# Fewer warm-up products, other orders in the opening stage, and three moved transposes in a transformer layer on eight cores

## The chip, the cores and the metric

The kernel runs on the 8 cores of one Trainium2 chip. Each core takes 16 of 128 graphs and shares nothing with the others. Its engines run side by side and meet through semaphores: TensorE (PE in the profile), VectorE (DVE), ScalarE (ACT), GpSimd (POOL) and SyncE (SP, which only issues loads and stores here). The metric is the time of the slowest core in microseconds (us).

## What is computed

One pre-norm transformer layer over 64-node graphs with an adjacency mask. Cut to what matters:

```python
def _layernorm(x, g, b, eps=1e-05):
    mu = jnp.mean(x, axis=-1, keepdims=True)
    var = jnp.var(x, axis=-1, keepdims=True)
    return (x - mu) * jax.lax.rsqrt(var + eps) * g + b
B, S, H = x.shape                      # 128, 64, 512
nx = _layernorm(x, ln1_g, ln1_b)
q = (nx @ Wq + bq).reshape(B, S, HEADS, HEAD_DIM)      # 8 heads of 64; k and v likewise
scores = jnp.einsum('bqhd,bkhd->bhqk', q, k) / np.sqrt(HEAD_DIM)
scores = jnp.where(adj_mask[:, None, :, :], scores, NEG)
attn = jax.nn.softmax(scores, axis=-1)
out = jnp.einsum('bhqk,bkhd->bqhd', attn, v).reshape(B, S, H)
x = x + out @ Wo + bo
nx = _layernorm(x, ln2_g, ln2_b)
return x + jax.nn.gelu(nx @ W1 + b1, approximate=False) @ W2 + b2      # W1: 512 x 2048
```

## The kernel before

A core has 1024 tokens: two tiles of 512, each of four sub-tiles of 128 rows, numbered 0 to 7. Norms are numbered `m`: 0 to 7 are the first norm of the eight sub-tiles, 8 to 15 the second. Every large product is made of three: each operand is split into a rounded part (`_hi`) and a remainder (`_lo`), and TensorE adds hi x lo, hi x hi and lo x hi (`three`, L824; `first_v`, L865, for the four V products of tile 0). So every weight chunk is cut twice: ScalarE writes `_hi` (`cut_hi`, L433), then GpSimd, or in two cases VectorE, writes `_lo` (`cut_lo`, L356 and L655).

A norm `m` takes, on VectorE, `row_stats` and `mean_and_variance`, on GpSimd `norm_power` (the power -1/2), and on VectorE `centre` and `normalise`, which leave `z`. TensorE then turns `z` by four transposes against `ident` (`turn`, L884), ScalarE takes the rounded part of the result (`out_zT`, L439) and VectorE the remainder (`lo_zT`, L650). For `m` from 12 to 15 VectorE turns `z` itself, by 16 block transposes each (its own `turn`, L639).

The order on each engine is written out by hand, and each engine works through its own list strictly. Four places matter here:

- **The opening (V stage).** SP loads x0, two chunks of Wv, x1, two more chunks, then x2, x3, Wq, Wk. TensorE multiplies `ident` by itself 9 times (`warm_up`, L989; the trace shows two instructions per product), spreads the scale and shift rows of the first norm over 128 partitions (`spread_ln1`, L981), warms up 8 times, turns sub-tile 0, warms up 5 times, and runs `first_v(0)` to `first_v(3)` of 12 products each; the turn of the next sub-tile stands before the seventh product. `centre(0)` waits for `spread_ln1`.
- **After it** come the four Q and four K units of tile 0 (12 products each); the first Q unit waits for `wq_lo` chunk by chunk.
- **Tile 1's projections, with tile 0's attention between them.** `turn(10)` stands before `project_out(3)`, which waits for `lo_o(3)` on VectorE.
- **The MLP of tile 0** (`hidden` with W1, `down` with W2, L947 and L964), while VectorE turns sub-tiles 4 to 7 for the second norm (`m` 12 to 15) between its `cut_h` steps, which make the operands of `down`.

Of the kernel before, what the change touches and what calls it, by code (L numbers as in the profile page):

```python
# [29 lines left out]
KC = DIM // P  # L30
# [3 lines left out]
SL = 4  # L34
TOK = SL * P
TILES = GRAPHS * NODES // TOK
SUBS = TILES * SL
# [6 lines left out]
STASH = 8  # L44
WARM_UP = (9, 8, 5)
RING = 8
# [8 lines left out]
def build_program():  # L55
# [27 lines left out]
    with ctx:  # L83
# [112 lines left out]
        zT_done = sem("zT_done")  # L196
        zT_hi_ready = sem("zT_hi_ready")
        zT_ready = sem("zT_ready")
# [52 lines left out]
        def turned_by_vector(m):  # L251

            return m >= SUBS + SL

# [21 lines left out]
        def _(sp):  # L276
# [3 lines left out]
            def load_wv(c):  # L280
                sp.dma_start(wv[2][:, c, :], chunked(Wv)[:, c, :]).then_inc(wv_loaded[c], 16)
# [10 lines left out]
            load_x(0)  # L292
            load_wv(0)
            load_wv(1)
            load_x(1)
            load_wv(2)
            load_wv(3)
            for n in range(2, SL):
# [44 lines left out]
        def _(pool):  # L343
# [33 lines left out]

            norm_power(0)
            norm_power(1)
            cut_lo(V_CHUNK)  # L380
            cut_lo(V_CHUNK + 2)
# [50 lines left out]
        def _(act):  # L432
# [73 lines left out]
            act.activation(table_probe[:, :], neg_half[:, :], ACT.Copy)  # L506
            cut_hi(V_CHUNK)
            out_zT(0)
            for c in range(1, KC):
                cut_hi(V_CHUNK + c)  # L510
            out_zT(1)
# [56 lines left out]
            for t in range(SL):  # L568
                n = SL + t
# [30 lines left out]
        def _(dve):  # L600
# [38 lines left out]
            def turn(m):  # L639

                dve.wait_ge(z_ready, m + 1)
                if m >= SUBS:
                    dve.wait_ge(zT_ready, m - SUBS + 1)
                source = z[:, m % 2, :].rearrange("p (c f) -> p c f", f=P)
                for a in range(0, P, 32):
                    for b in range(0, P, 32):
                        ins = dve.transpose(zT_rows[b:b + 32, m % SL, :, a:a + 32], source[a:a + 32, :, b:b + 32])  # L647
                ins.then_inc(zT_done, 1)
# [76 lines left out]
            row_stats(0)  # L725
            mean_and_variance(0)
            centre(0)
            normalise(0)
            row_stats(1)
            mean_and_variance(1)  # L730
            lo_zT(0)
            centre(1)
            cut_lo(V_CHUNK + 1)
            normalise(1)
            row_stats(2)
# [28 lines left out]
            for n in range(SL):  # L764
                if n < SL - 1:
                    apply_mask(n + 1)
                    shift(n + 1)
                lo_o(n)
                if n < SL - 1:
                    divide(n + 1)  # L770
                else:
                    lo_zT(SUBS + n - 1)
                residual(n)
                row_stats(SUBS + n)
                mean_and_variance(SUBS + n)
                centre(SUBS + n)
                if 0 < n < SL - 1:
                    lo_zT(SUBS + n - 1)
                normalise(SUBS + n)
# [20 lines left out]
            for t in range(SL):  # L800
                cut_h(2 + 2 * t)
                centre(SUBS + SL + t)
                normalise(SUBS + SL + t)
                cut_h(3 + 2 * t)
                turn(SUBS + SL + t)
            for q in range(2 + 2 * SL, FC - 5):
# [16 lines left out]
        def _(pe):  # L823
# [202 lines left out]
            transpose_probs(SL - 1)  # L1026
            unit(1, UNITS - 3, between=lambda: attend(SL - 1))
            turn(SUBS + SL - 2)
            project_out(SL - 1)
            unit(1, UNITS - 2)  # L1030
# [17 lines left out]
            for q in range(FC - STASH):  # L1048
                down(q)
                hidden(STASH + q)  # L1050
            for q in range(FC - STASH, FC - 2):
                down(q)
# [28 lines left out]
```

## Time and profile before

| | us |
|---|---|
| median of 3 runs | 312.88 |
| lowest and highest | 312.78, 313.34 |
| profiled execution, its time | 314.01 |
| its slowest core (3), first to last instruction | 312.5 |
| its quickest core (6) | 308.0 |

All rows below come from that one profiled execution, and from core 3 unless they name another. Its time lies 1.5 us above the span of core 3 and 1.1 us above the median of the runs. Times in rows count from the start of the core's span.

### The profile page before, as it was taken

To read this page: it belongs to the slowest core of one execution; us is meant where nothing else is said; L and a number is where in the kernel's file an instruction comes from. 1 tells how busy PE (TensorE), PEld (TensorE's weight loads), DVE (VectorE), ACT (ScalarE), POOL (GpSimd) and SP (SyncE) were. 2 spreads that over 40 slices of the span, in tenths; PEclk is the share of its full clock that TensorE was granted. 3 is DMA by queue.
4 is the path that set the end of the run, shared out by engine and by line. 5 is a ranking of instruction groups with operands and counts; after the bars stand their busy time and mean duration, and the time that the engine had idled before them with its cause. 6 is when DMAs were issued, how large, how long until landed. Compare 5 with 4: busy or idle time off the path is not lost.

```text
span 312.5 us, 5147 instructions; the slowest of 8 cores (308.0 to 312.5 us)
## 1 busy us (share of the span) xinstructions
PE 301.3 (96%) x1792; PEld 245.4 (79%) x1792; DVE 161.8 (52%) x308; ACT 93.0 (30%) x163; POOL 107.0 (34%) x94
## 2 busy tenths in 40 slices
PE   7979999999999999999999999999999999999994
PEld 5857788887876778777888888878888888888883
DVE  1585761446687553665589998964431212112123
ACT  2226435332345235556752213300101010100100
POOL 1345875893013516669099322700000000000000
PEclk9999999999999999999999999999999999999999
DMA  6999500000220095013290000000020000000003
GB/s 142 313 261 215 99 0 3 0 2 2 83 54 0 4 272 164 3 23 114 73 259 6 0 3 0 1 0 2 24 111 3 0 0 0 2 0 0 2 0 135
DMA packets 10302, 18.57 MB, mean 59 GB/s; under 512 B 1314, under 2 KB 1442, under 8 KB 10276
## 3 DMA queue, kind: packets, MB, share of 16 engines
q1 hardware_dynamic: 9840, 18.22, 20.7%
q8 instruction: 15, 0.25, 0.4%
q14 instruction: 11, 0.09, 0.1%
q10 hardware_dynamic: 436, 0.02, 0.1%
HBM read 16.14 MB, written 2.10 MB: 58 GB/s over the span
## 4 chain that ended last, share of the span: by engine, by line
PE 87%; DVE 6%; issue 4%; POOL 1%; ACT 1%; DVEq 0%; ACTq 0%; POOLq 0%
PE ps_unit L826 15%; PE ps_unit L828 14%; PE ps_unit L827 14%; PE ps_o L828 4%; PE ps_o L827 4%; PE ps_o L826 4%; PE ps_x L826 3%; PE ps_s L906 3%; PE ps_unit L992 3%; PE ps_x L828 2%; PE ps_x L827 2%; PE ps_s L826 2%; PE ps_s L828 2%; PE ps_pT L828 2%; PE ps_s L827 2%
## 5 line engine op out<-in xcount | busy, mean ns | idle before, releaser
L360 POOL TENSOR_TENSOR w_lo<-w_raw,w_hi 128x512 fp32r<-128x512 f32 x32 | 43.2, 1371 | 28.5 <-ACT w_hi L437 28.5
L497 ACT ACTIVATE h<-ps_unit,b_col 128x512 f32<-128x512 f32 x24 | 16.5, 687 | 116.5 <-PE ps_unit L828 116.5
L826 PE MATMUL ps_unit<-yT_lo,w_hi 128*128 128x512 f32 x128 | 50.5, 394 | 0.1
L712 DVE CAST h_hi<-h 128x512 fp32r<-128x512 f32 x32 | 14.8, 461 | 68.0 <-PE ps_o L828 67.9
L827 PE MATMUL ps_unit<-yT_hi,w_hi 128*128 128x512 f32 x128 | 49.9, 390 | 0.0
L828 PE MATMUL ps_unit<-yT_hi,w_lo 128*128 128x512 f32 x128 | 49.9, 390 | 0.0
L354 POOL TENSOR_TENSOR rstd<-var_eps,neg_half 128x1 f32<-128x1 f32 x16 | 11.4, 714 | 51.2 <-DVE var_eps L614 51.0
L826 PEld LDWEIGHTS ps_unit<-yT_lo,w_hi 128*128 128x128 f32 x128 | 24.0, 188 | 5.3 <-issue 0.2
L828 PEld LDWEIGHTS ps_unit<-yT_hi,w_lo 128*128 128x128 f32 x128 | 24.0, 188 | 5.1
L827 PEld LDWEIGHTS ps_unit<-yT_hi,w_hi 128*128 128x128 f32 x128 | 24.0, 188 | 4.8
L714 DVE TENSOR_TENSOR h_lo<-h,h_hi 128x512 fp32r<-128x512 f32 x32 | 24.9, 777 | 3.3
L826 PE MATMUL ps_o<-w_lo,h_hi 128*128 128x512 f32 x64 | 24.9, 389 | 0.0
L828 PE MATMUL ps_o<-w_hi,h_lo 128*128 128x512 f32 x64 | 24.9, 389 | 0.0
L827 PE MATMUL ps_o<-w_hi,h_hi 128*128 128x512 f32 x64 | 24.9, 389 | 0.0
L647 DVE STREAM_TRANSPOSE zT_rows<-z 32x128 f32<-32x128 f32 x64 | 19.4, 303 | 0.8
L437 ACT ACTIVATE w_hi<-w_raw 128x512 fp32r<-128x512 f32 x32 | 18.7, 622 | 0.0
L827 PEld LDWEIGHTS ps_o<-w_hi,h_hi 128*128 128x128 f32 x64 | 12.0, 188 | 2.5
L826 PEld LDWEIGHTS ps_o<-w_lo,h_hi 128*128 128x128 f32 x64 | 12.0, 188 | 2.5
L828 PEld LDWEIGHTS ps_o<-w_hi,h_lo 128*128 128x128 f32 x64 | 12.0, 188 | 2.5
L826 PE MATMUL ps_x<-wo_lo,oT_hi 128*128 128x512 f32 x32 | 13.1, 408 | 0.3 <-DVE oT_lo L690 0.3
L607 DVE BATCH_NORM_STATS2 stats<-rows 128x6 f32<-128x512 f32 x16 | 11.0, 690 | 4.5 <-DMA rows<-x 4.1
L826 PE MATMUL ps_unit<-zT_lo,wk_hi 128*128 128x512 f32 x32 | 13.2, 411 | 0.0
(119 smaller groups left out, 587.7 us busy)
## 6 DMA issues: line engine op xcount, KB each, us to landing
w_raw<-W SPq DMA_DIRECT2D x16, 256.0 KB, 6.3
w_raw<-W SPq DMA_DIRECT2D x4, 1024.0 KB, 6.7
rows<-x SPq DMA_DIRECT2D x8, 256.0 KB, 9.7
out<-rows SPq DMA_DIRECT2D x8, 256.0 KB, 2.2
wv_raw<-Wv SPq DMA_DIRECT2D x4, 256.0 KB, 8.0
wq_raw<-Wq SPq DMA_DIRECT2D x4, 256.0 KB, 8.6
wk_raw<-Wk SPq DMA_DIRECT2D x4, 256.0 KB, 9.3
wo_raw<-Wo SPq DMA_DIRECT2D x1, 1024.0 KB, 12.8
```

Source lines behind the costliest of these rows:

```text
L354: pool.tensor_tensor(rstd[:, m, :], var_eps[:, m, :], neg_half[:, :], ALU.pow).then_inc(rstd_ready, 1)
L360: pool.tensor_tensor(lo, raw, hi.bitcast(FP32), ALU.subtract).then_inc(w_ready_pool, 1)
L437: act.activation(hi, raw, ACT.Copy).then_inc(w_hi_ready, 1)
L497: act.activation(h[:, q % RING, :], ps_unit[q % 2][:, :], ACT.Gelu, bias=b1_col[:, q % FC:q % FC + 1])\
L607: dve.bn_stats(stats[:, m, :], rows[:, m % SUBS, :]).then_inc(stats_ready, 1)
L647: ins = dve.transpose(zT_rows[b:b + 32, m % SL, :, a:a + 32], source[a:a + 32, :, b:b + 32])
L712: dve.tensor_copy(h_hi[:, q % 2, :], h[:, q % RING, :]).then_inc(h_hi_ready, 1)
L714: dve.tensor_tensor(h_lo[:, q % 2, :], h[:, q % RING, :], h_hi[:, q % 2, :].bitcast(FP32), ALU.subtract)\
L826: pe.matmul(ps, lhs_hi, rhs_lo, start=start, stop=False)
L827: pe.matmul(ps, lhs_hi, rhs_hi, start=False, stop=False)
L828: return pe.matmul(ps, lhs_lo, rhs_hi, start=False, stop=stop)
L906: ins = pe.matmul(ps_s[part, hp, g, :], qT[i][part, hp, tokens], kT[i][part, hp, tokens], start=True, stop=True)
```

## The change

Numbers go down in `WARM_UP`, the lists of SP, VectorE, GpSimd and ScalarE are reordered in the opening, `turn(10)` is put behind `project_out(3)`, and norm 12 is turned by TensorE behind `hidden(9)` (the loop's `q == 1`), into the PSUM tile `ps_zT`. VectorE's `turn` waits for `zT_done` in place of `zT_ready`, so that the count stays in order. VectorE's `lo_zT(10)` moves from before `residual(3)` to behind `centre(11)`.

```diff
-WARM_UP = (9, 8, 5)
+WARM_UP = (4, 3, 1)
...
-            return m >= SUBS + SL
+            return m > SUBS + SL
...
             load_x(0)
-            load_wv(0)
-            load_wv(1)
             load_x(1)
-            load_wv(2)
-            load_wv(3)
+            for c in range(KC):
+                load_wv(c)
...
             norm_power(0)
+            cut_lo(V_CHUNK)
             norm_power(1)
-            cut_lo(V_CHUNK)
...
-            cut_hi(V_CHUNK)
+            for c in range(KC - 1):
+                cut_hi(V_CHUNK + c)
             out_zT(0)
-            for c in range(1, KC):
-                cut_hi(V_CHUNK + c)
+            cut_hi(V_CHUNK + KC - 1)
...
-                if m >= SUBS:
-                    dve.wait_ge(zT_ready, m - SUBS + 1)
+                dve.wait_ge(zT_done, m)
...
             mean_and_variance(0)
+            row_stats(1)
             centre(0)
             normalise(0)
-            row_stats(1)
             mean_and_variance(1)
+            centre(1)
+            normalise(1)
             lo_zT(0)
-            centre(1)
             cut_lo(V_CHUNK + 1)
-            normalise(1)
...
-                else:
-                    lo_zT(SUBS + n - 1)
                 residual(n)
...
-                if 0 < n < SL - 1:
+                if n:
                     lo_zT(SUBS + n - 1)
...
-                turn(SUBS + SL + t)
+                if turned_by_vector(SUBS + SL + t):
+                    turn(SUBS + SL + t)
...
+            project_out(SL - 1)
             turn(SUBS + SL - 2)
-            project_out(SL - 1)
...
                 hidden(STASH + q)
+                if q == 1:
+                    turn(SUBS + SL)
```

VectorE at the start of the kernel before: statistics are L607, L612 and L614, `centre` is L626, `normalise` L636, `lo_zT` L653, `cut_lo` L658.

```order
L607 BN_STATS stats<-rows 128x6
L612 BN_AGGR moments<-stats 128x2
L614 TENSOR_SCALAR var_eps<-moments 128x1
L626 SCALAR_TENSOR_TENSOR z<-rows,moments,ps_o 128x512
L636 SCALAR_TENSOR_TENSOR z<-z,rstd,ps_o 128x512
L607 BN_STATS stats<-rows 128x6
L612 BN_AGGR moments<-stats 128x2
L614 TENSOR_SCALAR var_eps<-moments 128x1
L653 TENSOR_TENSOR zT_lo<-ps_zT,zT_hi 128x4x128
L626 SCALAR_TENSOR_TENSOR z<-rows,moments,ps_o 128x512
L658 TENSOR_TENSOR wv_lo<-wv_raw,wv_hi 128x512
L636 SCALAR_TENSOR_TENSOR z<-z,rstd,ps_o 128x512
```

VectorE at the same place in the changed kernel (line numbers are two or three lower there).

```order
L605 BN_STATS stats<-rows 128x6
L610 BN_AGGR moments<-stats 128x2
L612 TENSOR_SCALAR var_eps<-moments 128x1
L605 BN_STATS stats<-rows 128x6
L624 SCALAR_TENSOR_TENSOR z<-rows,moments,ps_o 128x512
L634 SCALAR_TENSOR_TENSOR z<-z,rstd,ps_o 128x512
L610 BN_AGGR moments<-stats 128x2
L612 TENSOR_SCALAR var_eps<-moments 128x1
L624 SCALAR_TENSOR_TENSOR z<-rows,moments,ps_o 128x512
L634 SCALAR_TENSOR_TENSOR z<-z,rstd,ps_o 128x512
L650 TENSOR_TENSOR zT_lo<-ps_zT,zT_hi 128x4x128
L655 TENSOR_TENSOR wv_lo<-wv_raw,wv_hi 128x512
```

`z` of sub-tile 1 is now finished before the first `lo_zT`, and no longer behind it and the cut of `wv_lo`.

ScalarE in the kernel before, from its first cut on.

```order
L437 ACTIVATE wv_hi<-wv_raw 128x512
L447 ACTIVATE zT_hi<-ps_zT 128x4x128
L437 ACTIVATE wv_hi<-wv_raw 128x512 x3
L447 ACTIVATE zT_hi<-ps_x 128x4x128
L455 ACTIVATE v_63<-ps_unit 128x512
```

ScalarE in the changed kernel.

```order
L435 ACTIVATE wv_hi<-wv_raw 128x512 x3
L445 ACTIVATE zT_hi<-ps_zT 128x4x128
L435 ACTIVATE wv_hi<-wv_raw 128x512
L445 ACTIVATE zT_hi<-ps_x 128x4x128
L453 ACTIVATE v_63<-ps_unit 128x512
```

The rounded part of sub-tile 0 now stands behind three weight chunks and not behind one.

TensorE around `project_out(3)` in the kernel before (the last three products of the K unit, the turn, the first products with Wo).

```order
L826 MATMUL ps_unit<-zT_lo,wk_hi 128x512
L827 MATMUL ps_unit<-zT_hi,wk_hi 128x512
L828 MATMUL ps_unit<-zT_hi,wk_lo 128x512
L892 MATMUL ps_zT<-ident,z 128x128 x4
L826 MATMUL ps_x<-wo_lo,oT_hi 128x512
L827 MATMUL ps_x<-wo_hi,oT_hi 128x512
L828 MATMUL ps_x<-wo_hi,oT_lo 128x512
```

TensorE in the changed kernel, from the last three products with Wo on.

```order
L822 MATMUL ps_x<-wo_lo,oT_hi 128x512
L823 MATMUL ps_x<-wo_hi,oT_hi 128x512
L824 MATMUL ps_x<-wo_hi,oT_lo 128x512
L888 MATMUL ps_zT<-ident,z 128x128 x4
L822 MATMUL ps_unit<-zT_lo,wk_hi 128x512
```

The turn moved from one side of the 12 products of `project_out(3)` to the other.

## Rows read from the trace of the kernel before

**Rows 1.** Page, busy time by engine and the chain's shares

```profile
PE 301.3 (96%) x1792; PEld 245.4 (79%) x1792; DVE 161.8 (52%) x308; ACT 93.0 (30%) x163; POOL 107.0 (34%) x94
PE 87%; DVE 6%; issue 4%; POOL 1%; ACT 1%; DVEq 0%; ACTq 0%; POOLq 0%
```

**Rows 2.** TensorE's waits, 24 us to the end: total, times, longest (us)

```profile
PE ps_zT L892 <- DVE z L636: 1.0, 1, 1.0
PE ps_s L826 <- DVE h_lo L714: 0.6, 1, 0.6
```

**Rows 3.** TensorE's timeline: start, us, engine, line, out<-in, count [idle before]

```profile
2.09 4.18 PE L992 MATMUL ps_unit<-ident 128*128 128x128 f32 x18 [2.09 <-POOL ident L348]
6.20 2.08 PE L986 MATMUL ps_o<-ln_rows,ones 1*128 1x512 f32 x4
8.21 3.78 PE L992 MATMUL ps_unit<-ident 128*128 128x128 f32 x16
...
14.35 1.36 PE L880 MATMUL ps_unit<-wv_hi,zT_hi 128*128 128x512 f32 x4
...
17.36 0.63 PE L892 MATMUL ps_x<-ident,z 128*128 128x128 f32 x4 [1.19 <-DVE z L636]
...
19.22 1.07 PE L880 MATMUL ps_unit<-wv_hi,zT_hi 128*128 128x512 f32 x4
...
21.31 0.63 PE L892 MATMUL ps_zT<-ident,z 128*128 128x128 f32 x4 [0.56 <-DVE z L636]
```

**Rows 4.** TensorE's timeline on core 6, the same columns

```profile
5.67 1.13 PE L986 MATMUL ps_o<-ln_rows,ones 1*128 1x512 f32 x4
6.73 2.05 PE L992 MATMUL ps_unit<-ident 128*128 128x128 f32 x16
```

**Rows 5.** SP's timeline: issue of the third and fourth Wv chunk

```profile
2.91 0.90 SPq L281 DMA_DIRECT2D wv_raw<-Wv  x2
```

**Rows 6.** The third Wv chunk's time to landing: cores 3, 1 and 5

```profile
wv_raw<-Wv SPq DMA_DIRECT2D x1, 256.0 KB, 9.3
...
wv_raw<-Wv SPq DMA_DIRECT2D x1, 256.0 KB, 7.9
...
wv_raw<-Wv SPq DMA_DIRECT2D x1, 256.0 KB, 8.9
```

**Rows 7.** ScalarE's timeline

```profile
12.94 0.60 ACT L447 ACTIVATE zT_hi<-ps_zT 128x512 fp32r<-128x512 f32 x1 [7.62 <-PE ps_zT L892]
13.43 1.66 ACT L437 ACTIVATE wv_hi<-wv_raw 128x512 fp32r<-128x512 f32 x3
```

**Rows 8.** The chain in order of time, turn(3) and the end of the opening

```profile
25.26 0.64 PE ps_x L892 x4
...
31.64 0.47 PE ps_unit L826
```

**Rows 9.** VectorE's timeline around project_out(3)

```profile
99.84 1.70 DVE L636 SCALAR_TENSOR_TENSOR z<-z,rstd,b_row 128x512 f32<-128x512 f32 x1
101.46 0.74 DVE L690 TENSOR_TENSOR oT_lo<-ps_o,oT_hi 128x256 fp32r<-128x256 f32 x2
```

**Rows 10.** The chain in order of time around project_out(3) and turn(11)

```profile
101.80 0.63 PE ps_zT L892 x4
102.45 0.47 PE ps_x L826
...
110.23 0.44 PE ps_zT L892 x4
```

**Rows 11.** VectorE's timeline: normalise(12), turn(12), cut_h(9) and turn(15)

```profile
163.43 0.75 DVE L636 SCALAR_TENSOR_TENSOR z<-z,rstd,b_row 128x512 f32<-128x512 f32 x1 [0.17 <-DVE z L626]
...
167.24 5.04 DVE L647 STREAM_TRANSPOSE zT_rows<-z 32x128 f32<-32x128 f32 x16
...
195.63 0.47 DVE L712 CAST h_hi<-h 128x512 fp32r<-128x512 f32 x1 [0.96 <-PE ps_o L828]
...
197.72 5.05 DVE L647 STREAM_TRANSPOSE zT_rows<-z 32x128 f32<-32x128 f32 x16
```

## The prediction, made before the changed kernel was run

> **What bounds the kernel now.** I read the shares of busy time first. TensorE is busy for 301.3 of 312.5 us and holds 87% of the chain that ended last [rows 1]. So two things count: instructions added to or taken from TensorE, and the few places where it waits. Its longest waits after 24 us are 1.0 us for a `z` of the second norm and 0.6 us for an operand of `down` [rows 2]. The third view is TensorE's timeline of the opening [rows 3]. It shows fillers, then a wait of 1.19 us before the turn of sub-tile 1 at 17.36 and 0.56 us before that of sub-tile 2 at 21.31. The turn of sub-tile 3 follows at 25.26, and the first Q unit resumes at 31.64 behind `wq_lo` [rows 8]. From there on TensorE is nearly full. So a shift of the third turn shifts the end, less what is given back later.
>
> **The filler instructions and the clock.** On core 3 the first 18 fillers take 4.18 us, 232 ns each; on core 6 the 16 after the spread take 2.05 us, 128 ns each [rows 3, 4]. These are the 1.2 and the 2.4 GHz level. The profile's own column of the granted clock stands at 1.00 in both stretches, so the durations are the rows to go by. Core 3 ran fillers from 8.21 on without a gap and had the upper level by 14.35, when its V products began; core 6 had it by 6.73. At the upper level the V products start 0.23 us apart (four take 1.07 with the last one's tail) [rows 3]. For the lower level I have no row of such a product; the spread, 512 columns too, takes 2.08 there and 1.13 at the upper level [rows 3, 4], so I estimate 0.45 us.
>
> **The opening, step by step (core 3).** The first fillers are 8 instructions of 232 ns now and end at 3.95 in place of 6.20. The spread waits for its two small loads, which had landed by 5.67 at the latest (core 6 started then) [rows 4], so it ends between 6.0 and 7.7. `centre(0)` and `normalise(0)` took under 2 us and the turn 1.1, so sub-tile 0 is turned by about 10.9 at the latest, while before it stood behind fillers until 12.0 (8.21 + 3.78). This gain does not reach the products. ScalarE now cuts three Wv chunks ahead of `out_zT(0)`. The third was issued at 2.91 and landed 9.3 us later, at 12.2 [rows 5, 6]. In the new order it is still SP's fifth load, so I leave it at 12.2; x1 only trades places with chunks 0 and 1. The cut then takes 0.5 (three take 1.66), `out_zT(0)` 0.6 [rows 7], and with 0.3 us of hand-overs the first product starts at 13.7, where before it was at 14.35 [rows 3].
>
> Six products stand before `turn(1)`. At the lower level they take 6 x 0.45 = 2.7 us, so it starts at 16.4. Its `z` is ready before that, although GpSimd now cuts Wv chunk 0 ahead of `norm_power(1)`: if chunk 0 landed as late as chunk 2, at 12.2, then 0.6 for the cut on ScalarE, 1.4 on GpSimd, 0.6 for the power and 0.8 for `normalise` give 15.6, and it is two places ahead in the queue. The waits of `z` 1 behind `lo_zT(0)` and the 1.66 us cut of chunk 1, 1.19 us of TensorE's idle time, are gone, and what ends last in their place is the landing of chunk 2. So turn(1) moves from 17.36 to 16.4, 0.96 us earlier.
>
> From turn(1) to turn(2) the chain is unchanged: turn, `out_zT`, `lo_zT`, `centre`, `normalise`. It took 3.95 us twice [rows 3, 8]. If the turn itself runs at the lower level it takes some 0.4 more: turn(2) at 20.75 against 21.31, **0.55 us earlier**. If the clock rises with the first products, 0.96 are kept and more. I take 0.65. On core 5 chunk 2 landed 8.9 us after its issue [rows 6], 0.4 us sooner than on core 3, so core 3 stays the last.
>
> Everything behind turn(3), the `wq` cuts by ScalarE and GpSimd included, hangs on it and moves with it. The reordered GpSimd list costs nothing by the sum above.
>
> **turn(10) behind project_out(3).** In the kernel before TensorE waits 1.0 us for `z` 10 and turns it from 101.80 to 102.43; project_out(3) starts at 102.45 [rows 10]. `lo_o(3)`, which that waits for, ends at 102.20 [rows 9], and TensorE starts 0.25 us after such a release. So the turn lay wholly in the wait for `lo_o(3)`. Nothing in the new order brings `lo_o(3)` forward: it stands behind `normalise(10)`, which took 1.70 us, as before. TensorE now waits from 100.8 (101.80 less 1.0) to 102.45 with nothing to do, and the turn comes on top afterwards, at the price of a turn between products, 0.44 us [rows 10]. **Cost: 0.44 us.** `lo_zT(10)` then delays `normalise(11)` by 0.2 us, under the K unit, where 0.3 us and the added 0.44 are in hand: nothing.
>
> **turn(12) by TensorE.** It takes 5.04 us from VectorE and gives TensorE four transposes, 0.44 us [rows 10, 11]. TensorE waits for VectorE once in this stage, 0.6 us for `h_lo` [rows 2]. That operand is finished behind the turn of 15, at 197.72 to 202.77 [rows 11]. But this turn follows a `cut_h` that started at 195.63 after 0.96 us of waiting for TensorE: VectorE had caught up, and the work saved 28 us earlier cannot reach it. So the 0.6 us stay. `z` 12 is ready at 164.2 [rows 11], only one `cut_h` and its `centre` behind the release by down(0); TensorE has hidden(8), down(1) and hidden(9) between down(0) and the new turn, so the turn adds no wait. **Cost: 0.44 us.** A bound below: if the wait at 204 went, this edit would gain 0.16.
>
> **The sum.** -0.65 + 0.44 + 0.44 = +0.23 us on the profiled execution, 314.01 to 314.2. It lies 1.1 us above the median of the runs, against which the sum is +0.2 as well: 313.1. I leave 0.1 for executions whose slowest load is quicker than 12.2 and say 313.0.
>
> **Rivals.**
>
> *The loads land sooner, 26%.* On core 1 chunk 2 landed 7.9 us after issue, at 10.8 [rows 6]. If the slowest core were like that, turn(1) would start at 15.0 and turn(2) at 19.4, or 19.9 where the clock holds it up: 1.4 to 1.9 us gained in place of 0.65, and 0.88 of it paid: 311.9 to 312.4; with a landing 0.5 us sooner still, 311.4. For it: core 1 shows that such landings occur. Against it: only the slowest core counts, and one of eight will be late.
>
> *The clock stays low, 18%; this one ends slower.* With few fillers, and none between about 10 and 13.7, the engine meets the V products at the lower level. From turn(1) to turn(2) TensorE has 0.44 + 12 x 0.227 = 3.2 us of work at the upper level and twice that at the lower. If it rises at time g, turn(2) starts at 16.4 + 3.2 + (g - 16.4)/2. Up to g = 18.6 the chain covers this. On core 3 6.1 us passed between the fillers' start at 8.21 and the products at the upper level at 14.35; as long behind 13.7 is 19.8, and turn(2) at 21.3, so the opening gains nothing: 313.8. If it rises only at 22, turn(2) is at 22.4 and the time 314.9. The decision lies at g about 19.
>
> By the Trainium skill, TensorE: Matmul & The Clock Gate, Part 1, "the default state is throttled, and activity releases the throttle". By that rule taking fillers away buys time on VectorE's chain with TensorE's speed, which is this rival. The trace agrees on the two levels: 232 and 128 ns for the same filler.
>
> *VectorE's relief does close the wait at 204 us, 5%.* Then 0.6 less: 312.4.
>
> *The change does nothing, in that the same loads end the opening as before, 5%.* If z 1 or the spread were late, turn(1) stays at 17.36 and only the 0.88 us show: 313.8.
>
> *The forecast, 46%:* 312.4 to 313.5.
>
> **How the numbers follow.** A measurement of this kernel can tell about 0.2%, 0.63 us, from no change. Faster by more than that: 0.24, nearly all of the first rival. Slower by more: 0.22, nearly all of the clock rival and of the last one. Within: 0.54, the forecast, the closed wait at 204 us and what is left of the others. The range leaves out the ends of both sides: 311.9 to 313.9. Both signs share it; the likeliest case's own range is 312.4 to 313.5.
>
> **What would show it.** In the changed profile of a slow core: the first V product at landing of chunk 2 plus 1.5 us; four V products in 1.8 and not 1.07 us for the first group; no wait before turn(1), 0.9 us earlier than 17.36; TensorE idle 1.6 us, for `oT_lo`, before project_out(3), and four transposes of 0.44 us behind it; the 0.6 us wait for `h_lo` still there; three turns left on VectorE. It would be wrong if the V products started well before the third chunk's landing, if the lower level outlasted turn(2), or if the wait of `h_lo` vanished.

## The result: 1.7 us slower, and the profile after

The changed kernel takes 314.54 us (median of 5 runs, 314.13 to 314.59) against 312.88 of the kernel before (5 runs, 312.77 to 313.34): a ratio of 1.0044, 95% interval 1.003 to 1.0059. That is slower, and outside the range 311.9 to 313.9. The profiled execution took 314.59 us. All medians here are of executions in which the cores of both dies kept about the same granted clock; the runs e5, e7, e10 and e12 below were made on a chip where this clock also fell in the middle of the program, and only durations and the times of cores 4 to 7 are used of them. Line numbers of the changed kernel are 2 to 4 lower than before (`turn` is L888, `first_v` L876, VectorE's cast in `cut_h` L709 and its subtraction L711).

The page of the changed kernel, slowest core (4). It answers to [rows 1]:

```profile
span 312.9 us, 5083 instructions; the slowest of 8 cores (310.2 to 312.9 us)
PE 297.6 (95%) x1768; PEld 241.4 (77%) x1768; DVE 158.8 (51%) x292; ACT 93.2 (30%) x163; POOL 107.0 (34%) x94
PE 85%; DVE 5%; issue 4%; DMA 3%; ACT 1%; POOL 1%; SPq 1%; DVEq 0%; ACTq 0%; POOLq 0%
```

TensorE has 24 instructions fewer (14 warm-up products less, which are 28 instructions, and 4 transposes more), VectorE 16. A transfer is now in the chain with 3%: the opening waits for Wv. TensorE's waits on core 4 (total, times, longest), beside [rows 2]:

```profile
PE ps_unit L876 <- ACT zT_hi L445: 3.6, 1, 3.6
PE ps_unit L988 <- POOL ident L346: 2.1, 1, 2.1
PE ps_x L822 <- DVE oT_lo L687: 2.0, 2, 1.7
PE ps_s L822 <- DVE h_lo L711: 1.6, 1, 1.6
```

The last of these is the surprise. In [rows 2] that wait is 0.6 us, and the prediction let it stand at 0.6. It has grown by 1.0 us, on all eight cores alike (1.61 or 1.62).

TensorE's timeline of the opening on core 4 (start, us, engine, line, out<-in, count [idle before]), beside [rows 3]:

```profile
4.05 2.08 PE L982 MATMUL ps_o<-ln_rows,ones 1*128 1x512 f32 x4
...
8.07 1.09 PE L888 MATMUL ps_zT<-ident,z 128*128 128x128 f32 x4 [0.36 <-DVE z L634]
8.96 0.63 PE L988 MATMUL ps_unit<-ident 128*128 128x128 f32 x2
13.19 2.04 PE L876 MATMUL ps_unit<-wv_hi,zT_hi 128*128 128x512 f32 x4 [3.60 <-ACT zT_hi L445]
15.03 1.05 PE L876 MATMUL ps_unit<-wv_hi,zT_lo 128*128 128x512 f32 x2
15.88 0.94 PE L888 MATMUL ps_x<-ident,z 128*128 128x128 f32 x4
...
17.13 1.09 PE L876 MATMUL ps_unit<-wv_lo,zT_hi 128*128 128x512 f32 x4
...
20.15 0.63 PE L888 MATMUL ps_zT<-ident,z 128*128 128x128 f32 x4 [0.57 <-DVE z L634]
...
30.47 0.47 PE L822 MATMUL ps_unit<-zT_lo,wq_hi 128*128 128x512 f32 x1 [0.30 <-POOL wq_lo L358]
```

This is nearly the picture that was forecast. Four V products take 2.04 us, the lower level; six of them stand ahead of turn(1), 13.19 to 15.88, 2.69 us for a forecast of 2.7. Those from 17.13 on take 1.09 us again, the upper level. On core 6, whose opening ends last, four from 17.60 on still take 1.67 and four from 19.10 on 1.08. The opening ends at 30.47 here and at 30.76 on the slowest core in it (core 6), against 31.64 [rows 8].

TensorE's timeline at project_out(3), beside [rows 10]:

```profile
101.32 0.47 PE L822 MATMUL ps_x<-wo_lo,oT_hi 128*128 128x512 f32 x1 [1.65 <-DVE oT_lo L687]
```

An idle time of 1.65 us, all for `oT_lo`, as forecast (1.6); the turn comes on top behind it.

And VectorE's timeline ahead of the wait at 204 us, core 4, beside [rows 11]:

```profile
191.95 0.75 DVE L624 SCALAR_TENSOR_TENSOR z<-rows,moments,g_row 128x512 f32<-128x512 f32 x1
192.87 0.75 DVE L634 SCALAR_TENSOR_TENSOR z<-z,rstd,b_row 128x512 f32<-128x512 f32 x1 [0.17 <-DVE z L624]
195.48 1.50 DVE L709 CAST h_hi<-h 128x512 fp32r<-128x512 f32 x1 [1.85 <-PE ps_o L824]
197.08 1.59 DVE L711 TENSOR_TENSOR h_lo<-h,h_hi 128x512 fp32r<-128x512 f32 x1
198.59 5.04 DVE L644 STREAM_TRANSPOSE zT_rows<-z 32x128 f32<-32x128 f32 x16
203.66 0.43 DVE L709 CAST h_hi<-h 128x512 fp32r<-128x512 f32 x1
204.20 0.69 DVE L711 TENSOR_TENSOR h_lo<-h,h_hi 128x512 fp32r<-128x512 f32 x1
```

The cast of `cut_h(9)` took 0.47 us [rows 11] and takes 1.50 now. The turn of sub-tile 15 and the next `cut_h` follow it back to back, so its 1.03 us arrive whole at TensorE. GpSimd tells why. VectorE's `normalise(15)` and GpSimd's timeline before (core 3):

```profile
193.92 0.75 DVE L636 SCALAR_TENSOR_TENSOR z<-z,rstd,b_row 128x512 f32<-128x512 f32 x1 [0.17 <-DVE z L626]
194.31 1.51 POOL L360 TENSOR_TENSOR w_lo<-w_raw,w_hi 128x512 fp32r<-128x512 f32 x1 [4.15 <-ACT w_hi L437]
195.78 5.67 POOL L376 TENSOR_TENSOR rows<-rows,b_row 128x512 f32<-128x512 f32 x4
```

and GpSimd after (core 4):

```profile
194.15 1.29 POOL L358 TENSOR_TENSOR w_lo<-w_raw,w_hi 128x512 fp32r<-128x512 f32 x1 [4.15 <-ACT w_hi L435]
195.40 5.67 POOL L374 TENSOR_TENSOR rows<-rows,b_row 128x512 f32<-128x512 f32 x4
```

Before, VectorE's `normalise(15)` (193.92 to 194.67) overlapped GpSimd's last cut of W2, which took 1.51; the additions of b2 began at 195.78, 0.15 us *behind* the start of the cast. After, VectorE lacks the turn of 12 and had `normalise(15)` done at 193.62, ahead of the cut; the cut ran alone in 1.29, the additions began at 195.40, 0.08 us *ahead* of the cast, and the cast took as long as if it had waited for the first of them. In both traces the cast starts 1.32 or 1.33 us behind the start of the cut (194.31 and 195.63, 194.15 and 195.48); what moved against it are the additions, which follow the cut at once. So much the two traces suggest; the runs below test it.

### The profile page after: what moved, and what is told of

Same layout as the page of the kernel before. It is cut to its first block, busy times and chain, and to the rows that moved or that the text cites. A ratio compares the mean times of both kernels' runs of the same rounds, so it can differ in the third digit from the quotient of the medians.

```text
span 312.6 us, 5083 instructions; the slowest of 8 cores (310.2 to 312.9 us)
## 1 busy us (share of the span) xinstructions
PE 298.5 (95%) x1768; PEld 242.3 (78%) x1768; DVE 158.8 (51%) x292; ACT 93.2 (30%) x163; POOL 107.2 (34%) x94
## 4 chain that ended last, share of the span: by engine, by line
PE 86%; DVE 4%; issue 3%; DMA 3%; ACT 1%; POOL 1%; SPq 1%; DVEq 0%; ACTq 0%; POOLq 0%
PE ps_unit L822 15%; PE ps_unit L824 14%; PE ps_unit L823 14%; PE ps_o L824 4%; PE ps_o L822 4%; PE ps_o L823 4%; DMA wv_raw<-Wv 3%; PE ps_x L822 3%; PE ps_s L902 3%; PE ps_x L824 2%; PE ps_x L823 2%; PE ps_s L822 2%; PE ps_s L824 2%; PE ps_pT L822 2%; PE ps_pT L824 2%
## 5 line engine op out<-in xcount | busy, mean ns | idle before, releaser
L709 DVE CAST h_hi<-h 128x512 fp32r<-128x512 f32 x32 | 16.4, 513 | 71.7 <-PE ps_o L824 71.6
L711 DVE TENSOR_TENSOR h_lo<-h,h_hi 128x512 fp32r<-128x512 f32 x32 | 24.9, 777 | 3.3
L644 DVE STREAM_TRANSPOSE zT_rows<-z 32x128 f32<-32x128 f32 x48 | 14.5, 302 | 0.6
L822 PE MATMUL ps_s<-w_lo,h_hi 128*128 128x512 f32 x32 | 12.6, 394 | 1.6 <-DVE h_lo L711 1.6
```

Source lines behind the costliest of these rows:

```text
L709: dve.tensor_copy(h_hi[:, q % 2, :], h[:, q % RING, :]).then_inc(h_hi_ready, 1)
L711: dve.tensor_tensor(h_lo[:, q % 2, :], h[:, q % RING, :], h_hi[:, q % 2, :].bitcast(FP32), ALU.subtract)\
L822: pe.matmul(ps, lhs_hi, rhs_lo, start=start, stop=False)
```

## The experiments

For every run the table gives the median, the ratio to the kernel before on the same chip with its 95% interval, where the opening ends on the slowest core of the profiled execution, and the rest: from there to the start of VectorE's last addition on that core. The rest repeats to 0.1 us between kernels that agree behind the opening. The last column is the median less the rest and less 4.73 us; with that constant the kernel before gets its own 31.63, so the column is the opening of a median execution's slowest core, with any scatter of the last store in it.

| run | median us | ratio (95%) | opening ends | rest | opening by the median |
|---|---|---|---|---|---|
| before | 312.82 | 1 | 31.64 | 276.46 | 31.63 |
| changed | 314.54 | 1.0044 (1.003, 1.0059) | 30.76 | 278.52 | 31.3 |
| e1_turn12_back | 313.49 | 1.0018 (1.0009, 1.0027) | 30.89 | 276.94 | 31.8 |
| e2_turn10_back | 314.10 | 1.0046 (1.0034, 1.0058) | 30.95 | 278.02 | 31.4 |
| e3_opening_only | 312.85 | 1.0006 (0.9996, 1.0016) | 31.04 | 276.40 | 31.7 |
| e4_turn12_alone | 314.30 | 1.0051 (1.0039, 1.0063) | 31.62 | 277.96 | 31.6 |
| e5b_hold_b2 | 312.79 | 0.9999 (0.9981, 1.0018) | 30.38 | 276.63 | 31.4 |
| e6_fillers_before_v | 313.22 | 1.0019 (1.0008, 1.0029) | 29.27 | 278.47 | 30.0 |
| e7b_warm_up_back | 314.16 | 1.0047 (1.0034, 1.0059) | 29.38 | 278.48 | 30.9 |
| e10b_orders_only | 311.53 | 0.9955 (0.9933, 0.9977) | 29.46 | 276.39 | 30.4 |
| e11_warm_alone | 312.40 | 0.9985 (0.9973, 0.9996) | 30.33 | 276.46 | 31.2 |
| e13_before_hold | 311.98 | 0.997 (0.9957, 0.9982) | 31.63 | 275.86 | 31.4 |
| e14_orders_hold | 310.71 | 0.9928 (0.9913, 0.9942) | 30.12 | 275.63 | 30.4 |
| e15_orders_hold_949 | 311.03 | 0.9941 (0.9929, 0.9954) | 30.07 | 275.56 | 30.7 |

(e10b's opening and rest are from core 3; cores 6 and 7 of that execution ended the opening at 30.2 and 30.1.)

**The turn of 12, undone in the changed kernel.**

```diff
         def turned_by_vector(m):
-            return m > SUBS + SL
+            return m >= SUBS + SL
...
                 hidden(STASH + q)
-                if q == 1:
-                    turn(SUBS + SL)
```

> The changed kernel with one part undone: VectorE turns sub-tile 12 again. In the trace of the changed kernel VectorE's cast of cut_h(9) takes 1.50 us beside GpSimd's additions of b2, and TensorE waits 1.61 us for its h_lo at 204 us; before, the cast took 0.47 and the wait 0.60.
> Theory A (the relief of VectorE lets GpSimd's last cut of W2 run alone, so that its additions start ahead of the cast, which then takes 1.5 us): with the turn back the cast takes 0.47 us again, the wait at 204 us is 0.6, and the time is that of the changed kernel less 1.0 and less the 0.44 of TensorE's turn, about 1.45 us shorter (313.1).
> Rival B (the wait grew because everything ahead of it came 0.4 to 0.9 us later or sooner, turn of 12 or not): the cast stays at 1.50 and the wait at 1.6, and only the 0.44 of the turn is won (314.1).
> Rival C (the 1.6 us are lost to TensorE's clock or in the opening): the last stretch reads as in the changed kernel, 314.1 as well, and the distance from the end of the opening to the last VectorE instruction stays near 278.0.

The mechanism of theory A is there to the hundredth. VectorE and, in the second fence, GpSimd on core 4:

```profile
193.66 0.75 DVE L634 SCALAR_TENSOR_TENSOR z<-z,rstd,b_row 128x512 f32<-128x512 f32 x1 [0.17 <-DVE z L624]
195.39 0.46 DVE L709 CAST h_hi<-h 128x512 fp32r<-128x512 f32 x1 [0.98 <-PE ps_o L824]
```

```profile
194.07 1.50 POOL L358 TENSOR_TENSOR w_lo<-w_raw,w_hi 128x512 fp32r<-128x512 f32 x1 [4.15 <-ACT w_hi L435]
195.53 5.68 POOL L374 TENSOR_TENSOR rows<-rows,b_row 128x512 f32<-128x512 f32 x4
```

The cut takes 1.50 again, the additions start 0.14 us behind the cast, the wait is 0.6, and the rest is 1.58 us shorter than in the changed kernel (1.45 expected). The median fell by 1.05 only; the difference is in the opening's column (31.8), which scatters, as the runs of the opening show. B and C, with a wait of 1.6, are out.

**The turn of 10, undone in the changed kernel.**

```diff
             unit(1, UNITS - 3, between=lambda: attend(SL - 1))
-            project_out(SL - 1)
             turn(SUBS + SL - 2)
+            project_out(SL - 1)
```

> The changed kernel with one part undone: the turn of sub-tile 10 stands ahead of project_out(3) again. In the trace of the changed kernel TensorE is idle for 1.65 us for oT_lo before project_out(3), and the turn's 0.44 us stand behind it.
> Theory A (the turn fills a wait that is there anyway, as the prediction had it): the idle time splits into about 0.1 for z and 1.0 to 1.2 for oT_lo, project_out(3) starts at the same time, and the time is 0.44 us below that of the changed kernel (314.1).
> Rival B (what stands between there and 204 us takes the shift up, since TensorE waits there for VectorE anyway): the first hidden groups come 0.44 us sooner, the wait for h_lo at 204 us grows from 1.6 to 2.0, and the time is that of the changed kernel.
> Rival C (the collision of VectorE's cast with GpSimd's additions hangs on this shift): the cast of cut_h(9) takes 0.5 instead of 1.5 us and the time falls by 1.0 to 1.5 (313.1 to 313.5).

314.10: 0.44 less than changed, and the rest is 0.50 shorter. The turn stands in the wait again (idle 0.98 or 0.99 for `z`), and project_out(3) starts with the next instruction. The split that was expected, most of the idle time for `oT_lo`, was wrong: nearly all of it stands before the turn. Theory A; the cast stays at 1.50 on every core, so the shift by this turn isn't what makes it slow.

**The opening alone** (both edits above undone).

> The changed kernel with both turns as before (10 ahead of project_out(3), 12 by VectorE): only the changes to the opening are left.
> Theory A (the opening gains what the trace shows, 31.64 to 30.76 on the slowest core of each, and all of the loss lies in the two turns): the opening ends at 30.2 to 30.8 us on the slowest core, from there to the last VectorE instruction it is 276.5 us as before, and the time is 0.9 us below the kernel before (312.0), 2.5 below the changed kernel or somewhat less.
> Rival B (fewer warm-up products leave TensorE's clock at its lower level longer, and this costs later): faster by 0.3 at the most, or level with the kernel before (312.6 to 313.1).
> Rival C (VectorE, started sooner, only waits longer at 204 us): the wait there grows from 0.6 to 1.5 and the time is level with before.

312.85, level with before. B's time, and yet not the place that C names: the rest is 276.40, as before, and the wait at 204 us is 0.6. So the whole loss lies in the two turns, and the opening gains nothing in the median although its slowest core ended at 31.04 in the profile. The spans of the runs tell how. The kernel before has its slowest core between 311.1 and 311.4 us in 19 of its 23 runs, that is with the opening at 31.6. The slowest of e3's cores is anywhere from 310.7 to 312.2.

**The turn of 12 alone, in the kernel before.** The edit of e1 the other way round.

> The kernel before with one part of the change alone: TensorE turns sub-tile 12 behind the hidden group 9, and VectorE doesn't.
> Theory A (this part alone makes the cast slow and the wait long): the cast of cut_h(9) takes 1.50 us instead of 0.47, the wait for h_lo at 204 us is 1.6 instead of 0.6, the turn adds 0.44, and the kernel is 1.45 us slower than before (314.3).
> Rival B (the collision needs the other parts too, the shift of the opening or that of the turn of 10): the cast stays near 0.5 and the time is 0.44 above before (313.3).
> Rival C (as the prediction's rival: the relief closes the wait): 0.6 us less wait, 0.44 more turn, 312.7.

314.30 and a rest 1.50 longer: theory A, in both size and place. VectorE and GpSimd on core 6:

```profile
196.09 1.50 DVE L711 CAST h_hi<-h 128x512 fp32r<-128x512 f32 x1 [1.85 <-PE ps_o L828]
```

```profile
194.77 1.29 POOL L360 TENSOR_TENSOR w_lo<-w_raw,w_hi 128x512 fp32r<-128x512 f32 x1 [4.15 <-ACT w_hi L437]
196.01 5.68 POOL L376 TENSOR_TENSOR rows<-rows,b_row 128x512 f32<-128x512 f32 x4
```

This part of the change costs 1.5 us by itself: 0.44 for the transposes and 1.0 for the cast.

**The additions of b2 held**, in the changed kernel. GpSimd keeps its work and only starts it later:

```diff
             for c in range(2 + SL, FC):
                 cut_lo(W2_CHUNK + c)
+            pool.wait_ge(h_parts_ready, 10)
             for n in range(SL, SUBS):
                 add_b2(n)
```

> The changed kernel with one wait added: GpSimd's last four additions of b2 wait until VectorE has written the h_lo of the hidden group 9. All turns and the opening are as in the changed kernel.
> Theory A (GpSimd's addition beside it is what makes the cast of cut_h(9) take 1.50 us and its subtraction 1.59): the cast takes 0.43, the subtraction 0.69, the turn of sub-tile 15 starts 2.0 us sooner, the wait for h_lo at 204 us (1.61) is gone or 0.2 at most, and the time is 1.4 to 1.6 us below the changed kernel (313.0).
> Rival B (the cast is slow for another reason, such as the write of ScalarE to h or a full set of pending writes of its own): the cast stays at 1.50 and nothing is won (314.5).
> Rival C (the additions only meet the next cast): cast 0.43, but cut_h(10)'s cast and subtraction take 1.5 each, and 0.6 to 1.0 us of wait stay (313.7).

> The run of the changed kernel with GpSimd's additions of b2 held once more, on a chip where the kernel before has the 0.47 us cast. On the chip above the hold took the cast of cut_h(9) to 0.43 us and its subtraction to 0.69, and no wait for h_lo was left at 204 us; the time came out 0.12% below the kernel before, which had the slow cast itself there.
> Theory A: 1.4 to 1.6 us below the changed kernel, 0.0 to 0.4 us above before (312.8 to 313.2).
> Rival B (the wait is gone at 204 us, but comes back later because the turn of 15 and the additions run beside each other): 0.5 below the changed kernel or less (314.0 and above).

On the second run's core 7, VectorE, then GpSimd:

```profile
195.38 0.43 DVE L710 CAST h_hi<-h 128x512 fp32r<-128x512 f32 x1 [1.86 <-PE ps_o L825]
195.91 0.69 DVE L712 TENSOR_TENSOR h_lo<-h,h_hi 128x512 fp32r<-128x512 f32 x1
196.52 5.04 DVE L645 STREAM_TRANSPOSE zT_rows<-z 32x128 f32<-32x128 f32 x16
201.59 0.54 DVE L710 CAST h_hi<-h 128x512 fp32r<-128x512 f32 x1
```

```profile
196.81 5.04 POOL L374 TENSOR_TENSOR rows<-rows,b_row 128x512 f32<-128x512 f32 x4 [1.46 <-DVE h_lo L712]
```

Cast 0.43, subtraction 0.69, no wait of TensorE for `h_lo`; the additions run beside the transposes in 5.04 instead of 5.67 us, and only 0.1 us returns in the next cast. The rest is 1.9 us shorter than in the changed kernel, the median 1.75. Theory A; the rivals, with the cost at another cause or at the next cast, are out. The first run, e5, shows the same durations; its times stand below.

**The same hold in the kernel before.**

> The kernel before with GpSimd's last four additions of b2 held until VectorE has written the h_lo of group 9.
> Theory A (the 0.6 us wait at 204 us in the kernel before comes from the subtraction that takes 1.59 us beside the additions instead of 0.69): subtraction 0.69, wait gone, 0.6 us below the kernel before (312.2).
> Rival B (as the prediction put it, VectorE has caught up there and its own chain of cast, subtraction and the turn of 15 sets the wait): 0.2 or less (312.6 and above).

VectorE on core 4, then GpSimd:

```profile
195.82 0.46 DVE L713 CAST h_hi<-h 128x512 fp32r<-128x512 f32 x1 [0.98 <-PE ps_o L829]
196.38 0.69 DVE L715 TENSOR_TENSOR h_lo<-h,h_hi 128x512 fp32r<-128x512 f32 x1
```

```profile
194.49 1.50 POOL L360 TENSOR_TENSOR w_lo<-w_raw,w_hi 128x512 fp32r<-128x512 f32 x1 [4.15 <-ACT w_hi L438]
```

0.997 (0.9957 to 0.9982), the rest 0.60 shorter, the wait gone. Theory A. The 0.6 us of [rows 2] were the subtraction's 1.59 in place of 0.69, beside GpSimd. The cast still takes 0.46, as before, with the additions 1.46 us away: its last 0.03 us over the 0.43 are not theirs.

**The warm-up products of before in the changed kernel** (`WARM_UP` 9, 8, 5 for 4, 3, 1).

> The changed kernel with the warm-up products of before (9, 8, 5 instead of 4, 3, 1); load order and the orders of the V stage stay changed.
> Theory A (as the prediction has it: each product left out ahead of work that is ready takes its 0.45 us, at the lower level, off the path, and the first V product is late by the loads): the opening ends 0.3 to 0.6 us later than in the changed kernel and the time is 314.8 to 315.1.
> Rival B (the warm-up products bring TensorE's clock up sooner, and what they cost is given back): the granted clock reaches 1.0 at 11 to 14 us, not at 15 to 19, the opening ends 0.3 to 1.0 us sooner on the typical core, and the time is level with the changed kernel or 0.3 below (314.2 to 314.5).
> The two turns and the wait of 1.6 us at 204 us are untouched in both.

> The changed kernel with the warm-up products of before (9, 8, 5 instead of 4, 3, 1), once more, on a chip without the fall of the clock in the middle.
> Theory A (with x1 loaded second, TensorE waits 4 us for zT_hi ahead of the first V product; with few warm-up products it enters the V products at its lower clock, 2.04 us for the first four; with 9, 8, 5 they take 1.17): the opening of the slowest core ends 1 to 1.5 us sooner than with 4, 3, 1 and the time is 1.0 to 1.5 below the changed kernel (313.0 to 313.5).
> Rival B (the prediction's count, 0.45 us saved for each product left out): 0.3 to 0.6 above the changed kernel (314.8 to 315.1).

**The same opening with 9 products behind turn(0)** (4, 3, 9 for 4, 3, 1).

> The changed kernel with 9 instead of 1 warm-up products behind turn(0), (4, 3, 9): the added ones fall into the 3.6 to 4 us in which TensorE waits for zT_hi before the first V product.
> Theory A (what counts is that TensorE works ahead of the first V product, since its clock then rises sooner): the first four V products take 1.2 us instead of 2.04 on more of the cores, the openings end 0.5 to 1.3 us sooner, time 313.2 to 314.0.
> Rival B (the clock comes up by what was done before that, with the blocks of 9 and 8): first four products at 2.04 as in the changed kernel, openings as there or up to 0.4 later by the last fillers: 314.4 to 314.9.

TensorE's timeline of e6, core 2, the last to end its opening:

```profile
8.08 1.08 PE L888 MATMUL ps_zT<-ident,z 128*128 128x128 f32 x4 [0.36 <-DVE z L634]
8.96 3.09 PE L988 MATMUL ps_unit<-ident 128*128 128x128 f32 x18
13.56 1.17 PE L876 MATMUL ps_unit<-wv_hi,zT_hi 128*128 128x512 f32 x4 [1.51 <-ACT zT_hi L445]
...
15.03 0.60 PE L888 MATMUL ps_x<-ident,z 128*128 128x128 f32 x4
...
18.95 0.63 PE L888 MATMUL ps_zT<-ident,z 128*128 128x128 f32 x4 [0.56 <-DVE z L634]
```

The first V product comes later than in the changed kernel (13.56 against 13.19), and turn(1) sooner (15.03 against 15.88), since four products take 1.17 us and not 2.04. The first four products take 1.16 to 1.18 us on all eight cores of e7b and 1.16 to 1.45 in e6, where every core of the changed kernel has 2.04 or more. (It is not so in every execution: one core of e7 has 2.05 with 9, 8, 5, and one each of e5 and e5b 1.17 with 4, 3, 1.) So the 9, 8, 5 or 4, 3, 9 make the upper level likely here, not certain.

The lower level costs more than these four. In the changed kernel turn(1) starts 2.69 us behind the first V product (13.19, 15.88) and turn(2) 4.27 behind turn(1) (20.15); in e6 it is 1.47 (13.56, 15.03) and 3.92 (18.95). That is 1.22 and 0.35, together 1.6 us. From the first V product to the end of the opening it is 17.0 to 17.6 us on the eight cores of the changed kernel (17.28 on core 4) and 15.7 to 16.0 on those of e6; in the kernel before it was 17.29 on core 3 (14.35, 31.64). So behind the first V product the new orders win 1.6 us and the lower level takes 1.6 back.

e6's median is 1.3 us below the changed kernel: its theory A. In e7b the slowest opening of the profile is 1.4 us sooner as well, but its executions scatter from 313.52 to 315.03, the median is 0.4 lower, and by the ratios (1.0047 against 1.0044) there is no gain at all: A's time is missed, and whether e7b is faster than the changed kernel stays open. Its rival B asked for 314.8 and above, which the median does not reach.

**The new orders alone, and the fewer products alone.**

e10 and e10b are e3 with the first line of this diff, e11 is the kernel before with the second:

```diff
+WARM_UP = (9, 8, 5)
...
+WARM_UP = (4, 3, 1)
```

> The kernel before with the load order and the orders of VectorE, GpSimd and ScalarE in the V stage as changed; warm-up products (9, 8, 5) and both turns as before. The run with the whole opening changed (products 4, 3, 1) came out level with the kernel before (312.9 against 312.8).
> Theory A (the new orders help, and the lost warm-up products take the gain back through TensorE's clock): 312.2 to 312.5 here, and cores whose opening ends at 28 to 30.5 us.
> Rival B (the orders do nothing; the opening's end is set by the third and fourth chunk of Wv and by the clock): 312.8, with the slowest core's opening at 31.6 us as before.
> Rival C (the orders cost, the fewer products gain): 313.2 or more.

> The run of the new orders alone once more (load order and orders of VectorE, GpSimd and ScalarE in the V stage as changed; warm-up products 9, 8, 5 and both turns as before). On the chip of the run above the granted clock also fell in the middle of the program, and the kernel before itself had the 1.50 us cast there; in the undisturbed four cores the slowest took 311.9 us against 313.3 of the kernel before.
> Theory A (the orders alone gain, and the lost warm-up products take it back): 0.5 to 1.4 us below the kernel before (311.5 to 312.3), with the slowest core's opening at 30.2 to 31.1 us, where the run with both came out level.
> Rival B (neither part does anything to the slowest core): level with before, and the slowest core's opening at 31.6 us.

> The kernel before with one part of the change alone: 4, 3 and 1 warm-up products instead of 9, 8 and 5.
> Theory A (fewer products by themselves leave TensorE's clock low for longer, and this is worth more than the issue time that they save): granted clock at 1.0 only from 15 to 19 us on, openings of all cores later than before on the mean, slowest core 31.6 to 32.6 us, time 0.3 to 1.0 us above before (313.1 to 313.8).
> Rival B (as the prediction counts them: 0.45 us for each product that stands ahead of ready work): 0.3 to 0.6 below before (312.2 to 312.5).
> Rival C: level, since the third chunk of Wv sets the start of the V products in any case.

The orders alone gain 1.3 us (0.9955), theory A. Fewer products alone lose nothing; they gain 0.4 (0.9985, 0.9973 to 0.9996), which is rival B. Together they gain nothing (e3). So the two are not additive. e10b's median is of four executions only, 310.56 to 311.93; e14 below against e13, which also differ in the orders alone, gives 1.3 us as well (310.71 and 311.98). With the old load order the V products start one by one as chunks arrive. On core 6 of e11:

```profile
8.31 1.09 PE L892 MATMUL ps_zT<-ident,z 128*128 128x128 f32 x4 [0.35 <-DVE z L636]
9.19 0.64 PE L992 MATMUL ps_unit<-ident 128*128 128x128 f32 x2
10.34 1.19 PE L880 MATMUL ps_unit<-wv_hi,zT_hi 128*128 128x512 f32 x2 [0.52 <-ACT zT_hi L447]
```

TensorE is idle for 0.52 us there, not 3.6: the V products themselves keep it at work. With the new order, three chunks are cut ahead of `out_zT(0)`, and few products leave TensorE idle for 1.3 to 4.05 us (the changed kernel and e3) and at its lower level.

**The best version** (e14: new orders, products 9, 8, 5, both turns as before, additions held), and the same with its products dealt 9, 4, 9 (e15).

> Candidate for the best version: the new load order and the new orders of the V stage, the warm-up products of before, both turns as before, and GpSimd's last four additions of b2 held until the h_lo of group 9 is written.
> Theory A: the run of the orders alone less the wait of 0.6 us at 204 us, so 1.1 to 2.0 us below the kernel before (310.8 to 311.7).
> Rival B (the held additions end later and meet other work of VectorE or the last stores): as the orders alone, or slower.

> The best version so far (new orders, additions of b2 held, both turns as before: 310.7) with its warm-up products dealt 9, 4, 9 instead of 9, 8, 5. On the core whose opening ended last there (30.12 us) the second block of 16 products took 3.78 us and held turn(0) until 11.77.
> Theory A (the second block holds turn(0) on cores at the lower clock, the third fills a wait): turn(0) starts 1.5 to 1.9 us sooner on such cores, time 0.2 to 0.8 below (309.9 to 310.5).
> Rival B (the products of the second block bring the clock up, fewer of them leave it low): openings end later, 311 or more.

e14 takes 310.71 us, 0.9928 (0.9913 to 0.9942): 2.1 us below the kernel before and 3.8 below the changed one. e15 takes 311.03, 0.3 more. On the core that ends its opening last turn(0) does start 1.57 us sooner (10.20 against 11.77 in e14), as its theory A has it, but the 18 instructions of the third block then run until the first V product at 14.36 (14.39 in e14): they filled no wait. The time is at the edge of rival B's, but the openings of the profile are level (30.07 and 30.12), and the ratios' intervals overlap; dealing the products otherwise wins nothing. TensorE's waits of e14, core 2, from 24 us on:

```profile
PE ps_zT L889 <- DVE z L635: 1.0, 1, 1.0
PE ps_x L889 <- DVE z L635: 0.5, 1, 0.5
PE ps_x L823 <- DVE oT_lo L688: 0.3, 1, 0.3
PE ps_unit L823 <- POOL wq_lo L358: 0.3, 1, 0.3
```

**The kernel before, once more.**

> The kernel before, unchanged, for a second profile. Its first profiled execution took 314.01 us where its median is 312.8, and the slowest core had the end of its opening at 31.64 us and 3.7 us from VectorE's last instruction to the end of the span; four other kernels' profiles have 2.6 to 3.3 us there.
> Theory A (the median execution also has a core whose opening ends at 31.6 us, and the first profile was long by its end alone): 312.8, one core or more at 31.6 us, 2.5 to 2.8 us behind the last instruction of VectorE.
> Rival B (the first profile was long by its opening): 312.8 and the slowest core's opening ends at 30.4 to 30.8 us, so that the changed opening (30.76 in its profile) gained nothing.

On the chip of e5, e7, e10 and e12 the slowest of cores 4 to 7 took, in the median, 313.3 us for the kernel before, 313.2 for e12, 313.05 for e7, 311.9 for e10 and 311.65 for e5. e12 settles half of its question: a core ends its opening at 31.64 again, so rival B is out. How long the end behind VectorE's last instruction usually is, its other half, it leaves open; e13 had 2.4 us there with an opening of 31.63. And it shows more. VectorE on core 4 of this unchanged kernel, then TensorE's busy time and clock in a stretch before it:

```profile
190.69 0.75 DVE L636 SCALAR_TENSOR_TENSOR z<-z,rstd,b_row 128x512 f32<-128x512 f32 x1 [0.17 <-DVE z L626]
193.29 1.50 DVE L712 CAST h_hi<-h 128x512 fp32r<-128x512 f32 x1 [1.85 <-PE ps_o L828]
```

```profile
160.00:165.00 5.00, 5.00 (x22) 0.87 0.09 36
```

The cast takes 1.50 us on all eight cores of e12. TensorE ran at 0.87 from 160 to 165, while VectorE's instructions took there what they take at the same steps in the first trace of this kernel (cast 1.51 against 1.52, subtraction 1.59 in both, transposes 5.05 against 5.04). So VectorE had a lead, had `normalise(15)` done at 191.44, ahead of GpSimd's cut (191.97), and the additions went first (193.21 against 193.29). The slow cast came here without a turn by TensorE, with a lead of VectorE alone. Wherever the additions are not held, the traces show one of two pictures: where `normalise(15)` ends 0.4 to 0.5 us ahead of the start of the cut, the cut takes 1.29 and the cast 1.50; where it reaches 0.3 to 0.4 us into the cut, the cut takes 1.5 and the cast 0.45 to 0.48.

## Why the prediction was wrong, step by step

- **turn(10) behind project_out(3): right.** 0.44 forecast, 0.44 to 0.50 measured (e2), with the idle time of 1.65 us that was to show it.
- **turn(12) by TensorE: the price of the transposes right, the step behind it wrong.** The failed step reads "VectorE had caught up, and the work saved 28 us earlier cannot reach it. So the 0.6 us stay". The work saved did reach it, by way of GpSimd. Between the turn and the wait VectorE's lead took `normalise(15)` out of GpSimd's last cut, that put the additions of b2 ahead of the cast, and the wait became 1.61. The missing term is +1.0 us (e4: the turn alone +1.5; e1: +1.58 in the rest). The bound that was given went the wrong way too: it let this edit gain 0.16 at best and gave no loss beyond 0.44.
- **The opening: its steps right on the cores that ended last, its term mis-sized.** Landing plus 1.5 us (11.73 by the chain on core 4, first product at 13.19), 0.45 us a product, turn(1), all came as written or 0.5 us sooner. That core 3 would stay the last did not hold: its first product started at 11.82, and cores 6 and 4 ended last. The term -0.65 was the shift of one execution's slowest core; from profile to profile it came out as -0.88 (31.64 to 30.76). In the median it is 0.0 (e3: 1.0006, 0.9996 to 1.0016). Before, the slowest core stands at 31.6 in nearly every execution; after, eight cores with their own landings and clocks scatter over 2 us, and the maximum over them counts.
- **"Six products at the lower level" was priced against nothing.** The sum took the fewer products as given and never asked what the new orders give with the old count: -1.3 us (e10b), which the fewer products give back (e3 is level with before; opening 31.3 to 31.8 by the median with 4, 3, 1 in five kernels, 30.4 to 30.9 with 9, 8, 5 in three). This is the clock rival's mechanism, in a form between the forecast's and the rival's: TensorE was at its upper level before turn(2), but the lower level up to there cost 1.6 us (e6).

With the measured terms, +0.44 +0.44 +1.0 and 0.0 for the opening, the sum is +1.9; measured were +1.7.

## What to carry to other kernels

Where VectorE and GpSimd work side by side, look up in the trace which of them starts first and by how much, not only how long each takes: whether the additions started 0.15 us behind the cast or 0.08 us ahead of it decided over 1.0 us here, and taking work from VectorE lost it. Work of the engine that is not in a hurry (a bias addition for the end) can be held by one wait until the operand of the busy one is out. Where a warm-up fills a wait, price the instructions behind it at both levels of the clock before removing it, and size an opening by the slowest core of many executions.

## What the runs showed of the hardware

VectorE's cast of 128x512 from SBUF to SBUF takes 0.43 us alone (e5b) and 1.50 when an addition of GpSimd started 0.08 us ahead of it. It takes 0.45 to 0.49 when it starts about 0.2 us ahead of the recorded end of GpSimd's cut, whether the additions follow 0.15 us behind its start (before) or 1.46 us (e13). The subtraction with two operands takes 0.69 alone and 1.59 beside the additions; the transposes take 5.04 with or without them. The cast that lost, at 195.48, ended at 196.98, 1.58 us behind the start of the addition, while that addition took 1.29, about the shortest of the four (1.28), and so lost nothing. In these rows one engine waits and the other does not. The Trainium skill, SBUF — State Buffer, "Who interferes with whom", says of VectorE in its 2-port modes, which a cast can enter, and GpSimd: "Whoever issues first gets the shared pair for the whole instruction". The traces agree: 1.58 us is a little less than the addition (1.29) and a cast alone (0.43) one after the other.

The slowest core of the unchanged opening stands at 31.6 us in one execution after the other (before, e4, e12, e13), while its other cores end theirs anywhere from 27.6 us on. What holds it there is not shown by these runs.
